# Where the row maxima of an attention group are turned, and in which PSUM bank

## The edit

The turn of groups 1 and 2 is issued behind unit 0 of the next group. It writes bank 3 there. The units of groups 1 to 3 now all start in banks 0 and 1 and alternate with 2 and 3. Unit 0 of groups 2 and 3 waits for all maxima of the group ahead but the last. On VectorE the copy of group 1's turn stays behind the parts of group 1, and that of group 2's turn is put behind the maxima of unit 0 of group 3.

```diff
@@ slot_of
             if g == 0:
                 return 2 if u % 2 == 0 else 4
-            return 2 * (((NU + 1) * g + u + 1) % 2)
+            return 2 * (u % 2)
+
+        TURN_BANK = (2, 3, 3, 0)
@@ unit
                 elif u == 0:
-                    pe.wait_ge(S["maxed"], NU * (NG * b + g))
+                    pe.wait_ge(S["maxed"], NU * (NG * b + g) - 1)
                 elif u == 1:
                     pe.wait_ge(S["mrow_sb"], NG * b + g)
@@ maxima_as_rows
-                slot = slot_of(g, NU)
                 pe.wait_ge(S["m_parts"], NG * b + g + 1)
-                pe.matmul(PS[0:2 * GH * NT, slot, 0:P], Mparts[:, :, :, :].rearrange("p r j t -> p (r j t)"),
+                pe.matmul(PS[0:2 * GH * NT, TURN_BANK[g], 0:P], Mparts[:, :, :, :].rearrange("p r j t -> p (r j t)"),
                           ident[:, :], start=True, stop=True).then_inc(S["mt"], 1)
@@ attention (TensorE)
                         if s < NG and u < NU:
                             unit(b, s, u)
+                        if 2 <= s < NG and u == 0:
+                            maxima_as_rows(b, s - 1)
...
-                    if s < NG:
+                    if s == NG - 1:
                         maxima_as_rows(b, s)
@@ rows_of_maxima
-                slot = slot_of(g, NU)
                 dve.wait_ge(S["mt"], NG * b + g + 1)
                 at_least(dve, S["m_in"], 16 * (NG * b + g))
-                dve.tensor_copy(mrow[:, :], PS[0:2 * GH * NT, slot, 0:P]).then_inc(S["mrow_sb"], 1)
+                dve.tensor_copy(mrow[:, :], PS[0:2 * GH * NT, TURN_BANK[g], 0:P]).then_inc(S["mrow_sb"], 1)
@@ attention (VectorE)
                 for g in range(1, NG):
                     for u in range(NU):
                         maxima(b, g, u)
+                        if u == 0 and g == NG - 1:
+                            rows_of_maxima(b, g - 1)
                     parts_of_maxima(b, g)
-                    rows_of_maxima(b, g)
+                    if g in (1, NG - 1):
+                        rows_of_maxima(b, g)
```

## What the kernel has to compute

```python
scores = jnp.einsum('bqhd,bkhd->bhqk', q, k) * SCALE
scores = scores + causal_bias
attn = jax.nn.softmax(scores, axis=-1)
out = jnp.einsum('bhqk,bkhd->bqhd', attn, v)
```

## The kernel as it stood

| what | value |
|---|---|
| median time | 1018.57 us |
| span of the profiled execution | 1029.2 us |
| PE busy | 949.5 us (92%) |
| DVE busy | 683.1 us (66%) |
| ACT busy | 467.4 us (45%) |
| POOL busy | 359.7 us (35%) |
| PE idle until DVE wrote `Mparts` (L1039 waits for L1575) | 5.3 us in 8 times |
| DVE copies of the turned maxima (L1582) | 32, 279 ns median |

### One profiled run, no edit

One profiled execution on the slowest core, in us unless ns is written; L12 is line 12 of the kernel. 1 busy time (PEld: TensorE's weight loads), 2 busy tenths in 40 slices (PEclk: granted clock), 3 DMA queues, 4 the chain that ended last, 5 costly groups with the idle time before them and its releaser, 6 DMA issues.

```text
span 1029.2 us, 18970 instructions
## 1 busy us (share of the span) xinstructions
PE 949.5 (92%) x5860; PEld 719.0 (70%) x5860; DVE 683.1 (66%) x1451; ACT 467.4 (45%) x871; POOL 359.7 (35%) x605
## 2 busy tenths in 40 slices
PE   8789999999999999999999989885989998889996
PEld 6666866866766776775776766564756787778885
DVE  6474676577577577577577456554566338889998
ACT  5446356456446455555546535541222324434441
POOL 5223224514513612713614522423000034844540
PEclk9899999999999999999999987997999999999999
DMA  8956756355446435634544620266886652434431
GB/s 282 110 156 87 183 144 88 92 162 83 107 145 93 114 143 82 126 143 65 111 155 64 136 82 3 92 203 209 251 243 202 192 182 95 133 117 134 143 116 43
DMA packets 88187, 136.70 MB, mean 133 GB/s; under 512 B 9987, under 2 KB 63939, under 8 KB 86084
## 3 DMA queue, kind: packets, MB, share of 16 engines
q1 hardware_dynamic: 69636, 100.75, 40.5%
q0 software_dynamic: 6144, 16.79, 5.3%
q10 hardware_dynamic: 12352, 18.48, 5.3%
HBM read 79.36 MB, written 55.57 MB: 131 GB/s over the span
## 4 chain that ended last, share of the span: by engine, by line
PE 32%; issue 31%; POOL 15%; DVE 11%; DMA 3%; ACT 3%; SPq 1%; another core or an unknown queue 1%; POOLq 0%; DVEq 0%; ACTq 0%
PE PS L2029 7%; POOL PT L1852 6%; PE PS L1069 4%; PE PS L1027 3%; PE PS L1055 3%; POOL slots_in L665 3%; POOL h L1835 3%; PE PS L830 3%; PE PS L373 2%; DVE tmp L481 2%; PE PS L317 2%; POOL yg L2256 2%; POOL idle_p L1846 2%; PE PS L2012 2%; PE PS L1031 1%
## 5 line engine op out<-in xcount | busy, mean ns | idle before, releaser
L1564 DVE TENSOR_REDUCE Mneg<-PS 128x2 f32<-128x1024 f32 (+2 forms) x192 | 194.8, 1042 | 66.4 <-PE PS L1031 65.3
L1319 ACT ACTIVATE PT<-PS 128x512 f32<-128x512 f32 (+1 forms) x384 | 172.6, 530 | 116.2 <-PE PS L1055 114.1
L1846 POOL TENSOR_TENSOR idle_p<-neghalf 128x1 f32<-128x1 f32 x128 | 25.1, 196 | 303.5 <-ACT PT L1319 303.5
L1027 PE MATMUL PS<-ks,qs 96*128 96x256 f32 (+3 forms) x512 | 120.5, 345 | 3.2 <-issue 2.1
L1055 PE MATMUL PS<-qs,ks 96*128 96x512 f32 (+3 forms) x512 | 120.4, 353 | 2.6 <-ACT PT L1319 1.5
L2256 POOL DMA_INDIRECT yg<-slots_out,pos x64 | 93.2, 1457 | 69.7 <-DVE tmq L514 52.0
L1055 PEld LDWEIGHTS PS<-qs,ks 96*128 96x128 f32 x512 | 87.2, 192 | 37.9 <-ACT PT L1319 18.7
L830 PE MATMUL PS<-xnT,Wgu 128*128 128x512 f32 x384 | 103.3, 410 | 6.3 <-DVE h L1507 6.2
L2029 PE MATMUL PS<-Wes,xbT 128*128 x336 | 98.1, 403 | 6.1 <-DVE yb L2087 2.6
L1852 POOL TENSOR_SCALAR_AFFINE_SELECT PT<-PT 128x256 f32<-128x256 f32 x256 | 99.0, 410 | 0.0
L1069 PE MATMUL PS<-PT,V 128*32 128x512 f32 (+3 forms) x1024 | 88.6, 454 | 4.3 <-POOL PT L1852 3.4
(11 more groups left out here) (241 smaller groups left out, 1598.6 us busy)
## 6 DMA issues: line engine op xcount, KB each, us to landing
qs<-qk_parts SPq DMA_DIRECT2D x96, 128.0 KB
ks<-qk_parts SPq DMA_DIRECT2D x96, 128.0 KB
slots_out<-yb ACTq DMA_DIRECT2D x28, 384.0 KB, 3.3
xb<-slots_in SPq DMA_DIRECT2D x83, 128.0 KB, 2.6
qk_parts<-qhl SPq DMA_DIRECT2D x16, 512.0 KB, 2.7
qk_parts<-khl SPq DMA_DIRECT2D x16, 512.0 KB, 3.1
xn2T_parts<-xn2T SPq DMA_DIRECT2D x8, 1024.0 KB, 4.9
xT<-xn2T_parts ACTq DMA_DIRECT2D x7, 1024.0 KB
```

The source lines that it names most:

```text
L1027: pe.matmul(out, qs[:, hd, P * qt:P * qt + P], ks[:, hd, 0:keys], start=n % a_bank == 0, stop=False, skip_group_check=True)
L1319: act.activation(PT[:, g % 2, j, 512 * n:512 * n + width], PS[:, 4 + n, 0:width], ACT.Exp, scale=SCALE).then_inc(S["exped"], 1)
L1564: dve.tensor_reduce(out=Mneg[:, 0, qt, heads[0]:heads[-1] + 1], in_=all_of, op=ALU.max, axis=AX.X, negate=True).then_inc(S["maxed"], 1)
```

## On the chip

Run time went up by 2.3%.

The changed kernel took 1037.58 us (median of 4 runs, 1035.68 to 1042.40); the kernel before, beside it, 1018.33 us (1010.76 to 1018.82). The ratio is 1.0231, with a 95% interval of 1.0184 to 1.0278: slower by 1.8 to 2.8%. The two medians lie 19.3 us apart (1.9%), near the lower end of the interval.

What follows compares the result with a forecast made beforehand. The prediction took TensorE to bound the attention stage: a new 1.0 us wait less 0.1 us gained, over 8 sequences, gave 7.2 us, partly absorbed to +6.5 us. It predicted 1025 us, range 1015 to 1032.

Steps and rivals of the forecast that it cites:

- The gap from group 1 to 2 moves and does not close, worth 0.1 us: Group 1 to 2: unit 0 fills TensorE's 0.70 us idle time, unit 1 then waits for VectorE's copy; gain 0.1 us.
- the strongest way to a faster kernel: Group 1 to 2: 0.70 us won in all 8 sequences, 5.6 us, giving 1013 us; chance of over 1% faster 0.05.
- A new wait of about 1.0 us from group 2 to 3: Group 2 to 3: VectorE takes unit 0's maxima before the copy, so TensorE waits about 1.0 us for unit 1.
- its own 317.2: Group 2 to 3: the forecast start of the second unit, not at 315.90 to 316.2, after maxima (1.18 us) and copy (0.28 us).
- 7.2: Both boundaries: the sum of the loss, (1.0 - 0.1) us x 8 sequences = 7.2 us, before any absorption.
- A later DMA of the rows, perhaps 0.2 us a sequence: Group 2 to 3: the DMA leaves 1.5 us later, the transposed scores wanting it move less; may add 0.2 us.
- Some of the loss absorbed later: Later in the sequence: waits there absorb some of the 7.2 us, leaving +6.5 us.
- +6.5 us: Whole kernel: the forecast net loss, 7.2 us less some absorbed by later waits, giving 1025 us.

Runs made afterwards that it cites:

- the 19 later runs of the kernel before: The unchanged kernel before, run beside the four follow-up kernels: 1016.67 us (median, 1010.12 to 1025.07).
- the copy ahead of the maxima: Against the changed kernel, VectorE copies group 2's turned maxima ahead of the maxima of unit 0 of group 3: 1018.61 us, ratio to the kernel before 1.0018.
- the gap filled: Against the changed kernel, five matmuls with unread results put into TensorE's wait ahead of unit 1 of group 3: 1030.00 us, ratio to the kernel before 1.0167.
- the late copy alone: Against the changed kernel, TensorE's order and waits put back, VectorE's late copy and the banks kept: 1039.90 us, ratio to the kernel before 1.0231.

## Looking back

### Why the prediction was wrong

The main cause: VectorE, at the boundary from group 2 to 3, takes the maxima of unit 0 of group 3 (1.22 us) before it copies group 2's turned maxima (those that TensorE has transposed from columns into rows), and TensorE may not start unit 1 of group 3, the next block of scores, without that copy. TensorE idles 1.17 us, and in six of eight sequences its granted clock behind the idle time is 0.58 to 0.60 over the next 4 us. That order on VectorE alone, with TensorE's order put back, took 1039.9 us, as much as the whole change (1037.6 us); the change with the copy put first took 1018.6 us, where the kernel before took 1016.7 us beside it. The new banks alone took 1016.4 us and play no part.

**The gap from group 1 to 2 moves and does not close, worth 0.1 us: right at this boundary.** The turn, TensorE's transposing of the maxima, still follows the last of their high and low parts. Unit 0 of group 2 fills the old 0.70 us ahead of it, and 0.47 us come back ahead of unit 1, because that waits for the copy. From the copy to unit 1 it is 0.34 us, where it was 0.48 us. So the strongest way to a faster kernel, that the 0.70 us be won, did not come about.

**A new wait of about 1.0 us from group 2 to 3: right in mechanism, too small.** The value matmuls ahead of the boundary stand in the timeline of the kernel before as

```profile
314.68 0.42 PE L1069 MATMUL PS<-PT,V 128*32 128x128 f32 x8
```

and unit 1 of group 3 started at 315.90 there. From the one start to the other TensorE took 315.90 - 314.68 = 1.22 us before and 329.25 - 326.53 = 2.72 us after: 1.50 us more. Two things made the forecast small. Its 1.0 us is 317.2 less 316.2, but 316.18 is the start of unit 1 at the other boundary; against 315.90 its own 317.2 gives 1.3 us. And it put VectorE's maxima of unit 0 at 315.70. In the changed kernel they started 327.79 - 326.53 = 1.26 us behind the start of those value matmuls, which would be 315.94. Less the 0.14 us of the other boundary that is about 1.4 us a sequence, 11 us in eight, and not 7.2. The traces give the same 1.43 us between the kernel with only the banks changed and the one with the wait filled. Half of it, 0.70 us, is there with the copy put first as well, where TensorE waited for the copy at both boundaries, 6.9 us in 16 times: the moved turn wins nothing even then, and the forecast had no term for that.

**What the forecast left out: the clock.** It priced all work behind the wait at its old durations. In six of eight sequences the granted clock fell behind the wait: in the fourth, the 16 value matmuls took 2.70 us and not 1.71, and unit 1 to the transposed scores 4.02 us and not 2.52. This is 1.5 us in each of the six, as much as the wait itself. In the second sequence the same 1.17 us wait was followed by a clock of 1.00, and the stretch took 2.43 us. With five matmuls whose result nobody reads put into the wait, unit 1 started as late, the clock was 1.00 behind it in all eight sequences of the one trace, that of the fastest of four executions, and the stretch took 2.44 us; the kernel took 1030.0 us (1026.6 to 1039.6). So the fall comes with TensorE idling there, and not with the banks or the work that follows. Why it stayed away in two sequences of eight, at the same wait, is open. The Trainium skill, "TensorE: Matmul & The Clock Gate", section "Part 1: The HAM clock gate", says that the array's clock is gated to half, 1.2 GHz, or let through whole, 2.4 GHz, by how busy the engine has been. The trace agrees on the two levels: 1.00 in most of it, and 0.50 over the 13.66 us from 63.03 us; the 0.58 is a stretch that holds some of both.

**A later DMA of the rows, perhaps 0.2 us a sequence, which the forecast named and left out of its sum: it did not come.** The transposed scores waited for the DMA of the rows 0.3 us in one wait, before and after. The wait and the slow clock pushed them back as well.

**Some of the loss absorbed later: not by later waits of the chain.** In the trace of the changed kernel the stretch from group 3 to the next sequence is 48.11 us and was 48.84 us, but with only the banks changed it is 48.12 us as well, so it isn't the late turn that shortens it. The longer stretch stood only in the trace of the kernel before, an execution 10 us above its median; what made it is open.

The sum from the traces: 1.43 us x 8 for the waits and 1.53 us x 6 for the clock, 20.6 us. The medians lie 19.3 us apart, and 20.9 us against the 19 later runs of the kernel before; the measured ratio of 1.0231 is 23.5 us (18.7 to 28.3). The forecast had +6.5 us. The trace of the changed kernel also holds a stretch of 13.66 us at the lower clock in its first sequence, which began ahead of the changed boundaries; the kernel before had one as long in its last sequence. It isn't in the sum, and whether the change makes it more frequent is not shown.

### What to carry to other kernels

When a hand-over (a turn, then a copy by another engine) is moved behind a unit of work, follow both engines: whatever the second engine now does first is added to the first engine's wait, and an order that reads harmless on the engine with slack cost about 2% here. On TensorE a wait may have to be paid twice, as its own length and as the work behind it at the lower clock: here a wait of 1.17 us cost another 1.5 us in six sequences of eight, and waits of 0.46 us cost nothing more. Where such a wait is new, look at the granted clock behind it. Before relying on a gap being filled, ask which wait comes next: the unit that filled the gap of 0.70 us left 0.47 us of it standing one step later.

### What the runs showed of the hardware that was not expected

- A single idle stretch of TensorE of 1.17 us, in a stage where it is busy 96% of a sequence (78.78 of 81.96 us in the fourth), was followed by a granted clock of 0.58 to 0.60 over 4.02 us in six sequences, and by 1.00 in two. The length of the stretch alone doesn't decide it. Nor does the fall come at one instruction: in the third sequence the clock is down from the start of unit 1 (0.50 from 247.35 us), in the first it is still 1.00 over the 0.83 us behind that start.
- At the same place, 0.46 us of idle time (the copy ahead of the maxima) left the 16 value matmuls at 1.71 us, and so did none at all (the gap filled); behind 1.50 us (the late copy alone) they took 3.05 us in the fourth sequence, but 1.71 us in the first and the last.
- Five matmuls with a result that nobody reads, 1.25 us, stood in a wait that they did not shorten, and the clock was 1.00 behind it in all eight sequences of the trace. The whole execution of that trace had a granted clock of 0.971; the other three had 0.972, 0.963 and 0.955.
